# A decoder layer on one core: the swapped half of q and k moves into PSUM, and two projection units get fixed banks

## The chip, the cores and the metric

The kernel runs on one core of a Trainium2 chip. The metric is the device time of one execution in microseconds (us). Five engines work side by side: TensorE (PE, matrix products, which write to PSUM), VectorE (DVE), ScalarE (ACT), GpSimd (POOL) and SyncE (SP, which issues the transfers). Each takes its instructions in the order in which the program gives them, and they wait for each other through semaphores.

## The reference

Four sequences of 512 rows and 512 columns pass through one decoder layer in fp32: causal self-attention with 16 heads of 32 columns and a rotary position code on q and k, a cross-attention with a context of 256 columns, and a gated network with 2048 hidden columns. Each part adds its input and is normalized.

```python
q = _apply_rope((x @ Wq + bq).reshape(B, S, H, D), cos, sin)      # x * cos + x_rot * sin
k = _apply_rope((x @ Wk + bk).reshape(B, S, H, D), cos, sin)
scores = einsum('bshd,bthd->bhst', q, k) / sqrt(D)                # then the causal mask
out = einsum('bhst,bthd->bshd', softmax(scores), v)
x = _layernorm(x + out @ Wo + bo)
x = _layernorm(x + xattn(x, ctx))
x = _layernorm(x + (silu(x @ w_gate.T) * (x @ w_up.T)) @ w_down.T)
```

In x_rot the even and odd columns of a head change places, and one of them its sign. The kernel keeps q and k transposed, so a pair of columns is a pair of partitions.

## The kernel before

The work of the attention is cut into 16 groups of four heads (four groups to a sequence), and each group into 16 slots. In slot t PE makes one tile of scores (`scores`, into one of two halves of `ps`), a piece of a projection, and the transposes of the tile that came three slots before (`transposes`, into `pa`, `pb`, `pc`). DVE masks the scores and takes their maximum (`row_max`, L961), ACT takes the exponentials (`exp`, L758), and DVE and ACT carry the transposes to `pT`. In slot 4 of a group PE weighs the values of the group before (`weighted`, 56 small products).

The projections are units of up to 12 products of 128x512, and all of them go through two banks of PSUM, `pj`. A unit's first product waits until the unit ahead of it in the same bank has been read out (`emptied`). The slot at which a unit starts stands in `units()`, and a list written out by hand (`LAST`) takes the last groups. In a middle group the units are, by the slot at which they start:

- slot 3: q of the group after next, four pieces of three products (slots 3 to 6)
- slot 7: r, four transposes that spread the reciprocals of the softmax sums of the group before over partitions; ACT copies them out with `move_r` (L772)
- slot 8: k of the group after next, three pieces of four products (slots 8 to 10)
- slots 11 and 15: two units of v or of the output projection o

Banks are given out in turn, in the order of the starting slots (`n % 2`), so k follows q in q's bank.

Rotary code, for q and k alike: ACT takes the projection out of PSUM with its bias into `raw` (`project`, L748). DVE changes the places of partition pairs, from `raw` into the single buffer `swp` (`swap`, L945), and multiplies `swp` by the sines in place (`times_sin`, L949). POOL multiplies `raw` by the cosines (`times_cos`, L1194, behind the swap) and adds `swp` (`add`, L1199, which raises `rot_done`). ACT then casts the sum (`qk_hi`, L752), POOL takes the rest of the cast (`split_qk`, L1203), SP stores both. `swap` waits until the addition before has let go of `swp`.

The order of each engine is the order of these loops over slots: what stands at a smaller slot is issued first. In slots 11 and 12 of the second group of a sequence and 2 and 3 of the third POOL also splits the next sequence's input (`split_x`, L1218).

After the attention come the cross-attention and 64 steps of the gated network, which the change does not touch.

Of the kernel before, what the change touches and what calls it, by code (L numbers as in the profile page):

```python
# [18 lines left out]
ALU = mybir.AluOpType  # L19
# [12 lines left out]
TILES = 16  # L32
# [7 lines left out]
SWAP = [i ^ 1 for i in range(32)]  # L40
# [5 lines left out]
GROUPS = B * G  # L46
# [3 lines left out]


ROTATE, ADD, SPLIT_QK = 1, 3, 5
AV, RECIPS, NORMALIZE, SPLIT_O = 20, 23, 25, 26
BEGIN, END = -29, SCORES + 24
SPLIT_W = {(1, 0): (-22, -20), (2, 0): (-8, -8)}
SPLIT_LATE = {(3, 0): 8, ("o", 0): 10, ("o", 1): 12, ("o", 2): 14, ("o", 3): 17}
# [22 lines left out]
          10: [("m", 0)], 11: [("m", 1)], 12: [("m", 2)], 13: [("m", 3)], 14: [("u", 0), ("u", 1)], 15: [("u", 2), ("u", 3)]}  # L79


def units():

    out = []
    for n in range(GROUPS):
        out.append((("q", n), TILES * n - 29, (3, 3, 3, 3)))
        out.append((("k", n), TILES * n - 24, (4, 4, 4)))
        out.append((("r", n), TILES * n + RECIPS, (4,)))
    out.append((("b", 0), 11, (1, 1, 1, 1)))
    for b in range(B):  # L90
        for s in range(ST):
            out.append((("v", ST * b + s), TILES * G * b - 21 + (0, 4, 16, 20)[s], (3, 3, 3, 3)))
            out.append((("o", ST * b + s), TILES * G * b + (75, 79, 91, 95)[s], (3, 3, 3, 3)))
    late = {unit[0] for unit in LAST}
    out = sorted([unit for unit in out if unit[0] not in late], key=lambda unit: unit[1])
    return [unit + (n % 2,) for n, unit in enumerate(out)] + LAST


UNITS = units()
# [1 line left out]
PLACE = {unit[0]: (unit[3], BANKS[unit[3]].index(unit[0])) for unit in UNITS}  # L101
STARTS = {key: start for key, start, counts, _ in UNITS}
ENDS = {key: start + len(counts) - 1 for key, start, counts, _ in UNITS}
# [12 lines left out]
def program(nc, ctx, d, out):  # L116
    def sb(name, shape, dt=F32, on=ctx):
        return on.enter_context(nc.sbuf_tensor(name, shape, dt))

    def sem(name):  # L120
        return ctx.enter_context(nc.semaphore(name))
# [7 lines left out]
    with ExitStack() as first:  # L129
# [5 lines left out]
        cos, sin = sb("cos", [P, S], F32, first), sb("sin", [P, S], F32, first)  # L135
        raw, swp = sb("raw", [P, 2, S], F32, first), sb("swp", [P, S], F32, first)
# [52 lines left out]
    over = [pj[:, 0, :], pj[:, 1, :], pv[:]]  # L189
# [19 lines left out]
    swap_done, sin_done, cos_done, rot_done = (sem(f"{n}_done") for n in ("swap", "sin", "cos", "rot"))  # L209
# [68 lines left out]
    def emptied(eng, key):  # L278

        kind, n = key  # L280
        done = {"q": raw_done[0], "k": raw_done[1], "v": v_done, "b": bo_done, "r": r_done, "o": z_done,
                "c": cqk_moved, "e": e_done, "t": t1lo_done, "a": alo_done, "m": z2_done[0], "u": t2lo_done}[kind]
        eng.wait_ge(done, n + 1)
# [430 lines left out]
    def _(act):  # L714
        def split_w(n, k):

            act.wait_ge(w_in[n], 16)
            if n in ("v", "o"):
                act.copy((wv_hi if n == "v" else wo_hi)[:, k, :], stage[n][:, k * E:(k + 1) * E]).then_inc(w_hi_done[n], 1)
            else:  # L720
                act.copy(w_hi[:, n, :, :, :].rearrange("p a k m -> p (a k m)"), stage[n]).then_inc(w_hi_done[n], 1)

        def split_x(n):

            k = n % KT
            if n < KT:
                act.wait_ge(x0_in[k], 16)
                act.copy(xT_hi[:, k, :], prob[:, k, :]).then_inc(xhi_done, 1)
            else:
                if k == 0:  # L730
                    full(act, ("k", n - 1))
                act.wait_ge(x_in[n % 2], 16 * ((n - KT) // 2 + 1))
                act.copy(xT_hi[:, k, :], x_raw[:, n % 2, :]).then_inc(xhi_done, 1)

        def project(key):
            kind, n = key
            src = over[PLACE[key][0]]
            full(act, key)
            if kind == "v":
                act.copy(vg[n // ST % 2][:, n % ST, :], src).then_inc(v_done, 1)  # L740
            else:
                u = "qk".index(kind)
                if n:
                    act.wait_ge(stored[u], 32 * n)
                else:
                    act.wait_ge(const_in, 48)
                c = 3 * (n % G) + u
                act.activation(raw[:, u, :], src, ACT.Identity, bias=bcol[:, c:c + 1]).then_inc(raw_done[u], 1)  # L748

        def split_qk(n, u):  # L750
            act.wait_ge(rot_done, 2 * n + u + 1)
            act.copy(qk_hi[:, u, :], raw[:, u, :]).then_inc(qkhi_done, 1)  # L752

        def exp(t):
            n, i, s = t // TILES, t % TILES, ROW[t % ST]
            w = (s + 1) * P
            act.wait_ge(max_done, t + 1)
            act.activation(prob[:, t % PROBS, 0:w], prob[:, t % PROBS, 0:w], ACT.Exp, bias=nmax[:, n % 2, i:i + 1], scale=-1.0,  # L758
                           accum_out=rsum[:, n % 2, s, i // ST:i // ST + 1]).then_inc(exp_done, 1)

        def move_a(h):
            if h >= 4:
                act.wait_ge(av_done, h // 4)
            act.wait_ge(t_done, ST * h + 1)
            act.copy(pT[:, h % 4, 0:8 * P].rearrange("p (k u m) -> p u k m", u=2, m=P)[:, 1, :, :],
                     pa[:].rearrange("p (k m) -> p k m", m=P)).then_inc(a_moved, 1)

        def move_r(n):
            full(act, ("r", n))
            if n:  # L770
                act.wait_ge(olo_done, n)
            act.copy(o[:], over[PLACE["r", n][0]]).then_inc(r_done, 1)  # L772

        def layer_norm(n):

            s = n % ST
            act.wait_ge(nmr_done, n + 1)
            act.activation(res[:, s, :], res[:, s, :], ACT.Identity, bias=nmr[:, s:s + 1], scale=rstd[:, s:s + 1]).then_inc(x1_done, 1)
# [9 lines left out]
        def context_move(b, u):  # L788
            filled(act, b, cqk_full, "c", u)
            act.activation(cqk[:, u, :], over[bank(b, "c", u)], ACT.Identity, bias=pbias[:, u:u + 1]).then_inc(cqk_moved, 1)  # L790
# [75 lines left out]
        for t in range(BEGIN, END):  # L866
            if 0 <= t < SCORES:
                exp(t)
            if t % ST == 1 and 0 <= t - 5 < SCORES:
                move_a((t - 5) // ST)  # L870
            for key, start, counts, _ in UNITS:
                if key[0] in "qkv" and t == ENDS[key]:
                    project(key)
            for n in range(GROUPS):
                for u in range(2):
                    if t == ENDS["qk"[u], n] + SPLIT_QK:
                        split_qk(n, u)
                if t == TILES * n + RECIPS + 1:
                    move_r(n)
            for n in range(B * ST):  # L880
                if t == ENDS["o", n] + 5:
                    layer_norm(n)
            for (n, k), (at, _) in SPLIT_W.items():
                if t == at:
                    split_w(n, k)
            for (n, k), at in SPLIT_LATE.items():
                if t == at:
                    split_w(n, k)
            b, at = t // (TILES * G), t % (TILES * G)
            if t >= 0 and b < B - 1 and at in SPLIT_X:  # L890
                split_x(KT * (b + 1) + SPLIT_X.index(at))
            if t == SPLIT_CONTEXT:
                context_half(0)
            for (kind, n), start, counts in CONTEXT:
                if t == ENDS[kind, n] + 1:
                    if kind == "c":
                        context_move(0, n)
                    elif kind in "tau":
                        t_half(0, kind, n)
                if t == ENDS[kind, n] + 2:  # L900
                    if kind == "c":
                        context_cast(0, n)
                    elif kind == "e":
                        energy_exp(0, n)
            if t == FIRST_GU:
                gu_half(0)
            if t == FIRST_DN:
                dn_half(0)
            if t == FIRST_STEP:
                step(0)  # L910
# [9 lines left out]
    def _(dve):  # L920
# [15 lines left out]
        def split_x(k):  # L936

            dve.wait_ge(xhi_done, k + 1)
            dve.tensor_tensor(xT_lo[:, k, :], prob[:, k, :], xT_hi[:, k, :].bitcast(F32), ALU.subtract).then_inc(xlo_done, 1)

        def swap(n, u):
            dve.wait_ge(raw_done[u], n + 1)
            if n or u:
                dve.wait_ge(rot_done, 2 * n + u)
            dve.stream_shuffle(swp[:], raw[:, u, :], SWAP).then_inc(swap_done, 1)  # L945

        def times_sin(n, u):
            dve.wait_ge(swap_done, 2 * n + u + 1)
            dve.tensor_tensor(swp[:], swp[:], sin[:], ALU.mult).then_inc(sin_done, 1)  # L949

        def row_max(t):

# [432 lines left out]
```

## Time and profile before

| what | value |
|---|---|
| runs, median (lowest to highest) | 1029.1 us (1025.57 to 1030.14) |
| profiled execution | 1029.37 us, its span 1027.6 us |
| PE busy | 977.9 us, 95% of the span |
| DVE, ACT, POOL busy | 628.3, 494.0, 352.0 us |
| granted clock of PE, mean | 0.988 |
| chain that ended last | PE 79%, POOL 6%, DVE 5%, issue 4%, ACT 4% |

A span is the time from the first to the last instruction of the program. Matrix products overlap, so PE's busy time is not its load: the distance between the starts of two products tells more. In the timeline, "ps" is a tile of scores, "pj" a projection, "heads" what `move_r` writes.

### The profile page before, as it was taken

The numbers are of one execution on the slowest core, as the hardware profiler recorded it, in microseconds if no ns is written. First come the engines' busy times: TensorE is split into PE (matmuls) and PEld (weight loads), VectorE is DVE, ScalarE is ACT, GpSimd is POOL, SyncE is SP. The second block draws the span as 40 slices with busy tenths as digits, with TensorE's granted clock in tenths as the row PEclk, the third lists the DMA queues.
The fourth block names the chain that finished last, engine by engine and source line by source line (L and its number), as shares of the span: only waits on it lengthen the run. The fifth ranks groups of instructions, "written<-read, shape, count | busy, mean of one in ns | idle before, by whom it ended". The sixth has DMA issues, their size and how long they took to land.

```text
span 1027.6 us, 15734 instructions
## 1 busy us (share of the span) xinstructions
PE 977.9 (95%) x5416; PEld 792.2 (77%) x5416; DVE 628.3 (61%) x1341; ACT 494.0 (48%) x1078; POOL 352.0 (34%) x356
## 2 busy tenths in 40 slices
PE   7879999999998889899999999999999999999997
PEld 5657777777776667688888888888888888888886
DVE  5677787778874787655544475454476444564434
ACT  5576766777774674344432344332444422333332
POOL 2566646655864523222112141111141121131112
PEclk9998999999999999899999999999999999999999
DMA  5976666955765661262221244221244212243201
GB/s 219 245 184 157 172 180 157 247 138 145 217 165 133 185 172 55 93 227 75 88 93 62 92 164 164 71 84 63 92 169 159 92 63 77 83 178 113 93 31 42
DMA packets 45486, 134.53 MB, mean 131 GB/s; under 512 B 5472, under 2 KB 5600, under 8 KB 42720
## 3 DMA queue, kind: packets, MB, share of 16 engines
q1 hardware_dynamic: 45408, 133.52, 42.5%
q8 instruction: 45, 0.74, 0.3%
q14 instruction: 33, 0.27, 0.1%
HBM read 104.14 MB, written 25.17 MB: 126 GB/s over the span
## 4 chain that ended last, share of the span: by engine, by line
PE 79%; POOL 6%; DVE 5%; issue 4%; ACT 4%; DMA 2%; SPq 0%; DVEq 0%; POOLq 0%; ACTq 0%
PE pu L588 17%; PE pg L588 17%; PE pd L588 17%; PE pj L536 10%; PE pj L588 5%; PE pv L579 4%; PE ps L551 2%; ACT prob L758 2%; PE pa L564 2%; PE pb L564 2%; PE pj L594 2%; POOL raw L1194 1%; DVE prob L961 1%; POOL raw L1199 1%; POOL raw L1203 1%
## 5 line engine op out<-in xcount | busy, mean ns | idle before, releaser
L1284 POOL TENSOR_TENSOR g_lo<-gated,g_hi 128x512 fp32r<-128x512 f32 x63 | 81.3, 1290 | 429.3 <-ACT g_hi L849 429.3
L758 ACT ACTIVATE prob<-prob,nmax 128x512 f32<-128x512 f32 (+3 forms) x256 | 143.8, 562 | 109.5 <-DVE nmax L961 109.2
L961 DVE CUSTOM_DVE_ANT_0 prob<-ps,mask 128x512 f32<-128x512 f32 (+3 forms) x256 | 122.6, 484 | 80.2 <-PE ps L551 76.8
L1071 DVE TENSOR_TENSOR dn_lo<-f_raw,dn_hi 128x512 fp32r<-128x512 f32 x63 | 51.2, 812 | 114.3 <-ACT dn_hi L833 114.3
L551 PE MATMUL ps<-ks,qs 128*128 128x256 f32 (+2 forms) x256 | 106.3, 417 | 11.2 <-DVE nmax L961 8.2
L1092 DVE SCALAR_TENSOR_TENSOR half<-th,pg 128x512 f32<-128x512 f32 x63 | 43.2, 686 | 100.5 <-ACT th L840 100.5
L588 PE MATMUL pd<-dn_hi,g_hi 128*128 128x512 f32 x252 | 100.0, 397 | 0.0
L840 ACT ACTIVATE th<-pg 128x512 f32<-128x512 f32 x63 | 37.7, 598 | 127.6 <-PE pg L588 127.6
L588 PE MATMUL pd<-dn_lo,g_hi 128*128 128x512 f32 x252 | 98.4, 390 | 0.0
L588 PE MATMUL pd<-dn_hi,g_lo 128*128 128x512 f32 x252 | 98.1, 389 | 0.0
L849 ACT CAST g_hi<-gated 128x512 fp32r<-128x512 f32 x63 | 39.1, 621 | 118.8 <-DVE gated L1099 118.8
L833 ACT CAST dn_hi<-f_raw 128x512 fp32r<-128x512 f32 x63 | 39.3, 623 | 107.0 <-PE pd L588 107.0
L1063 DVE TENSOR_TENSOR gu_lo<-f_raw,gu_hi 128x1024 fp32r<-128x1024 f32 x64 | 78.4, 1224 | 13.8 <-ACT gu_hi L826 13.8
L1194 POOL TENSOR_TENSOR raw<-raw,cos 128x512 f32<-128x512 f32 x32 | 49.0, 1530 | 91.0 <-DVE swp L945 91.0
L551 PEld LDWEIGHTS ps<-ks,qs 128*128 128x128 f32 x256 | 49.6, 194 | 25.8 <-DVE nmax L961 14.1
L588 PE MATMUL pg<-x2T_hi,gu_hi 128*128 128x512 f32 x252 | 67.6, 390 | 0.0
L588 PE MATMUL pu<-x2T_lo,gu_hi 128*128 128x512 f32 x252 | 67.5, 390 | 0.0
L588 PE MATMUL pg<-x2T_hi,gu_lo 128*128 128x512 f32 x252 | 67.4, 389 | 0.0
L588 PE MATMUL pg<-x2T_lo,gu_hi 128*128 128x512 f32 x252 | 67.4, 389 | 0.0
L588 PE MATMUL pu<-x2T_hi,gu_lo 128*128 128x512 f32 x252 | 67.4, 389 | 0.0
L588 PE MATMUL pu<-x2T_hi,gu_hi 128*128 128x512 f32 x252 | 67.4, 389 | 0.0
L826 ACT CAST gu_hi<-f_raw 128x1024 fp32r<-128x1024 f32 x64 | 66.7, 1042 | 0.0
(198 smaller groups left out, 2237.6 us busy)
## 6 DMA issues: line engine op xcount, KB each, us to landing
f_raw<-in_w_ffn SPq DMA_DIRECT2D x64, 768.0 KB, 4.3
qs<-qk_scratch SPq DMA_DIRECT2D x64, 256.0 KB, 4.7
ks<-qk_scratch SPq DMA_DIRECT2D x60, 256.0 KB, 7.7
qk_scratch<-qk_hi SPq DMA_DIRECT2D x32, 256.0 KB, 2.0
qk_scratch<-raw SPq DMA_DIRECT2D x32, 256.0 KB, 2.0
res<-in_x SPq DMA_DIRECT2D x4, 1024.0 KB, 4.9
x_scratch<-res SPq DMA_DIRECT2D x4, 1024.0 KB, 5.4
x<-x_scratch SPq DMA_DIRECT2D x4, 1024.0 KB, 4.8
```

The lines of the kernel that those rows point to most:

```text
L536: mm = pe.matmul(over[at], *pairs[i], start=i == 0, stop=i == len(pairs) - 1)
L551: pe.matmul(ps[:, t % 2, 0:w], qs[n % 2][:, r, s * P:(s + 1) * P], ks[n % 2][:, r, 0:w], start=True, stop=True).then_inc(s_done, 1)
L564: mm = pe.transpose(dst[:, c:c + P], prob[:, t % PROBS, k * P:(k + 1) * P], ident[:])
L588: mm = pe.matmul(dst, stationary(k)[a], moving(k)[c], start=(first and part == 0 and k == 0), stop=(final and part == 2 and k == n - 1))
L758: act.activation(prob[:, t % PROBS, 0:w], prob[:, t % PROBS, 0:w], ACT.Exp, bias=nmax[:, n % 2, i:i + 1], scale=-1.0, accum_out=rsum[:, n ...
L826: act.copy(gu_hi[:, i % 2, :, :, :].rearrange("p u k m -> p (u k m)"), f_raw[i % NR][:, 0:2 * KT * P]).then_inc(guhi_done, 1)
L961: dve.tensor_tensor_reduce(prob[:, t % PROBS, 0:w], ps[:, t % 2, 0:w], mask[:, S - w:S], -D ** -0.5, 3e38, ALU.add, ALU.min, accum_out=nma ...
L1063: dve.tensor_tensor(gu_lo[:, i % 2, :, :, :].rearrange(flat), f_raw[i % NR][:, 0:2 * KT * P], gu_hi[:, i % 2, :, :, :].rearrange(flat).bit ...
L1071: dve.tensor_tensor(lo, f_raw[i % NR][:, 2 * KT * P:], hi.bitcast(F32), ALU.subtract).then_inc(dnlo_done, 1)
L1092: dve.scalar_tensor_tensor(half[:], th[:], 1.0, gate_bank(i), ALU.add, ALU.mult).then_inc(gate_read, 1)
L1194: pool.tensor_tensor(raw[:, u, :], raw[:, u, :], cos[:], ALU.mult).then_inc(cos_done, 1)
L1284: pool.tensor_tensor(lo, gated[:], hi.bitcast(F32), ALU.subtract).then_inc(glo_done, 1)
```

## The change

In groups 1 to 13 of q and k (`in_bank`) the swap writes the exchanged partitions into the PSUM bank that the projection was read from, and `times_sin` reads them there and writes `swp`. The swap no longer waits for the addition before; `times_sin` does. The bank is given free by `times_sin` and not by `project`. Banks are fixed now: q and b in bank 0, k and r in bank 1, v and o by their starting slot (11 in bank 0, 15 in bank 1). The unit r starts two slots earlier, at slot 5 of the group, and `move_r` follows one slot behind it.

```diff
--- before.py
+++ after.py
@@ -50,7 +50,7 @@
 
 
 ROTATE, ADD, SPLIT_QK = 1, 3, 5
-AV, RECIPS, NORMALIZE, SPLIT_O = 20, 23, 25, 26
+AV, RECIPS, NORMALIZE, SPLIT_O = 20, 21, 25, 26
 BEGIN, END = -29, SCORES + 24
 SPLIT_W = {(1, 0): (-22, -20), (2, 0): (-8, -8)}
 SPLIT_LATE = {(3, 0): 8, ("o", 0): 10, ("o", 1): 12, ("o", 2): 14, ("o", 3): 17}
@@ -79,6 +79,16 @@
           10: [("m", 0)], 11: [("m", 1)], 12: [("m", 2)], 13: [("m", 3)], 14: [("u", 0), ("u", 1)], 15: [("u", 2), ("u", 3)]}
 
 
+def pj_bank(key, start):
+
+    return {"q": 0, "k": 1, "r": 1, "b": 0}.get(key[0], start % TILES // 12)
+
+
+def in_bank(n):
+
+    return 0 < n < GROUPS - 2
+
+
 def units():
 
     out = []
@@ -93,7 +103,7 @@
             out.append((("o", ST * b + s), TILES * G * b + (75, 79, 91, 95)[s], (3, 3, 3, 3)))
     late = {unit[0] for unit in LAST}
     out = sorted([unit for unit in out if unit[0] not in late], key=lambda unit: unit[1])
-    return [unit + (n % 2,) for n, unit in enumerate(out)] + LAST
+    return [unit + (pj_bank(unit[0], unit[1]),) for unit in out] + LAST
 
 
 UNITS = units()
@@ -278,6 +288,9 @@
     def emptied(eng, key):
 
         kind, n = key
+        if kind in "qk" and in_bank(n):
+            eng.wait_ge(sin_done, 2 * n + "qk".index(kind) + 1)
+            return
         done = {"q": raw_done[0], "k": raw_done[1], "v": v_done, "b": bo_done, "r": r_done, "o": z_done,
                 "c": cqk_moved, "e": e_done, "t": t1lo_done, "a": alo_done, "m": z2_done[0], "u": t2lo_done}[kind]
         eng.wait_ge(done, n + 1)
@@ -875,7 +888,7 @@
                 for u in range(2):
                     if t == ENDS["qk"[u], n] + SPLIT_QK:
                         split_qk(n, u)
-                if t == TILES * n + RECIPS + 1:
+                if t == ENDS["r", n] + 1:
                     move_r(n)
             for n in range(B * ST):
                 if t == ENDS["o", n] + 5:
@@ -938,15 +951,21 @@
             dve.wait_ge(xhi_done, k + 1)
             dve.tensor_tensor(xT_lo[:, k, :], prob[:, k, :], xT_hi[:, k, :].bitcast(F32), ALU.subtract).then_inc(xlo_done, 1)
 
+        def swapped(n, u):
+
+            return over[PLACE["qk"[u], n][0]] if in_bank(n) else swp[:]
+
         def swap(n, u):
             dve.wait_ge(raw_done[u], n + 1)
-            if n or u:
+            if not in_bank(n) and n + u:
                 dve.wait_ge(rot_done, 2 * n + u)
-            dve.stream_shuffle(swp[:], raw[:, u, :], SWAP).then_inc(swap_done, 1)
+            dve.stream_shuffle(swapped(n, u), raw[:, u, :], SWAP).then_inc(swap_done, 1)
 
         def times_sin(n, u):
+            if in_bank(n):
+                dve.wait_ge(rot_done, 2 * n + u)
             dve.wait_ge(swap_done, 2 * n + u + 1)
-            dve.tensor_tensor(swp[:], swp[:], sin[:], ALU.mult).then_inc(sin_done, 1)
+            dve.tensor_tensor(swp[:], swapped(n, u), sin[:], ALU.mult).then_inc(sin_done, 1)
 
         def row_max(t):
```

On VectorE, in slots 11 to 14 of the fifth group (k of the group after next; "ISA" is `row_max` and its read of the maximum), before:

```order
L945 STREAM_SHUFFLE swp<-raw 128x512 [waits rot_done,raw_done1]
L961 ISA prob,nmax<-ps,mask 128x512 [waits t_done,s_done]
L961 ISA nmax 128x1
L949 TENSOR_TENSOR swp<-swp,sin 128x512 [waits swap_done]
L961 ISA prob,nmax<-ps,mask 128x384 [waits t_done,s_done]
L961 ISA nmax 128x1
L961 ISA prob,nmax<-ps,mask 128x128 [waits t_done,s_done]
L961 ISA nmax 128x1
```

and now:

```order
L962 STREAM_SHUFFLE pj<-raw 128x512 [waits raw_done1]
L980 ISA prob,nmax<-ps,mask 128x512 [waits t_done,s_done]
L980 ISA nmax 128x1
L968 TENSOR_TENSOR swp<-pj,sin 128x512 [waits swap_done,rot_done]
L980 ISA prob,nmax<-ps,mask 128x384 [waits t_done,s_done]
L980 ISA nmax 128x1
L980 ISA prob,nmax<-ps,mask 128x128 [waits t_done,s_done]
L980 ISA nmax 128x1
```

The order is the same; the swap's output is `pj`, and the wait for `rot_done` has gone from the swap to the product with the sines.

On TensorE, in slots 5 to 8 of the same group (`pj<-xT` is q up to the 128x512 scores, and k behind them; `pj<-ident,rb` is r), before:

```order
L536 MATMUL pj<-xT_lo,w_hi 128x512
L564 MATMUL pb<-ident,prob 128x128
L551 MATMUL ps<-ks,qs 128x256
L536 MATMUL pj<-xT_hi,w_hi 128x512
L536 MATMUL pj<-xT_hi,w_lo 128x512
L536 MATMUL pj<-xT_lo,w_hi 128x512
L564 MATMUL pc<-ident,prob 128x128 x2
L551 MATMUL ps<-ks,qs 128x256
L534 MATMUL pj<-ident,rb 128x128 x4
L564 MATMUL pa<-ident,prob 128x128 x4
L551 MATMUL ps<-ks,qs 128x512
L536 MATMUL pj<-xT_hi,w_hi 128x512
```

and now:

```order
L549 MATMUL pj<-xT_lo,w_hi 128x512
L547 MATMUL pj<-ident,rb 128x128 x4
L577 MATMUL pb<-ident,prob 128x128
L564 MATMUL ps<-ks,qs 128x256
L549 MATMUL pj<-xT_hi,w_hi 128x512
L549 MATMUL pj<-xT_hi,w_lo 128x512
L549 MATMUL pj<-xT_lo,w_hi 128x512
L577 MATMUL pc<-ident,prob 128x128 x2
L564 MATMUL ps<-ks,qs 128x256
L577 MATMUL pa<-ident,prob 128x128 x4
L564 MATMUL ps<-ks,qs 128x512
L549 MATMUL pj<-xT_hi,w_hi 128x512
```

The four transposes of r stand ahead of the last piece of q and no longer between q and k. The last row, k's first product, waited for q's `project` and waits now for `move_r`.

On ScalarE, in slots 6 to 9 of a middle group ("raw" is `project`, "heads" is `move_r`), before:

```order
L748 ACTIVATE raw<-pj,bcol 128x512 [waits stored0,pj_full0]
L758 ACTIVATE prob,rsum<-prob,nmax 128x256 [waits max_done]
L758 ACTIVATE prob,rsum<-prob,nmax 128x512 [waits max_done]
L772 COPY heads<-pj 128x512 [waits olo_done,pj_full1]
L758 ACTIVATE prob,rsum<-prob,nmax 128x384 [waits max_done]
L765 COPY pT<-pa 128x4x128 [waits t_done,av_done]
L758 ACTIVATE prob,rsum<-prob,nmax 128x128 [waits max_done]
L748 ACTIVATE raw<-pj,bcol 128x512 [waits stored1,pj_full0]
```

and now:

```order
L761 ACTIVATE raw<-pj,bcol 128x512 [waits stored0,pj_full0]
L785 COPY heads<-pj 128x512 [waits olo_done,pj_full1]
L771 ACTIVATE prob,rsum<-prob,nmax 128x256 [waits max_done]
L771 ACTIVATE prob,rsum<-prob,nmax 128x512 [waits max_done]
L771 ACTIVATE prob,rsum<-prob,nmax 128x384 [waits max_done]
L778 COPY pT<-pa 128x4x128 [waits t_done,av_done]
L771 ACTIVATE prob,rsum<-prob,nmax 128x128 [waits max_done]
L761 ACTIVATE raw<-pj,bcol 128x512 [waits stored1,pj_full1]
```

`move_r` has moved over two exponentials and follows `project` of q at once.

## Rows read from the trace of the kernel before

**Rows 1.** Busy time by stretch: us, PE, PEld, DVE, ACT, POOL, PEclk, DMA share, GB/s.
```profile
79.20:103.60 24.40, 23.36 (x156) 17.91 (x155) 17.19 (x49) 14.76 (x43) 14.48 (x12) 0.82 0.65 162
...
125.60:147.60 22.00, 21.66 (x168) 17.20 (x166) 16.80 (x50) 15.05 (x44) 10.03 (x9) 1.00 0.65 168
...
169.60:192.70 23.10, 21.78 (x168) 17.07 (x165) 19.18 (x55) 16.43 (x46) 18.93 (x21) 1.00 0.80 219
...
77.60:87.90 10.30, 8.82 (x40) 6.71 (x44) 5.86 (x18) 6.79 (x21) 7.69 (x7) 0.50 0.61 174
```

**Rows 2.** Waits, 79.2 to 303.8 us: total us, times, longest us.
```profile
PE pa L564 <- ACT pT L765: 4.4, 13, 0.9
...
PE ps L551 <- DVE nmax L961: 2.1, 10, 0.2
```

**Rows 3.** Timeline, fifth group, slots 11 and 12 to 15: start us, us, instruction.
```profile
140.77 0.38 PE L564 MATMUL pc<-ident,prob 128*128 128x128 f32 x2
...
140.91 0.37 PE L551 MATMUL ps<-ks,qs 128*128 128x256 f32 x1
...
141.58 0.39 PE L536 MATMUL pj<-wo_hi,oT_lo 128*128 128x512 f32 x1
...
141.81 0.60 PE L564 MATMUL pa<-ident,prob 128*128 128x128 f32 x4
...
143.52 1.30 POOL L1203 TENSOR_TENSOR raw<-raw,qk_hi 128x512 fp32r<-128x512 f32 x1 [0.36 <-ACT qk_hi L752]
...
143.72 1.64 DVE L949 TENSOR_TENSOR swp<-swp,sin 128x512 f32<-128x512 f32 x1
...
145.33 0.38 PE L564 MATMUL pc<-ident,prob 128*128 128x128 f32 x2
...
145.89 0.38 PE L551 MATMUL ps<-ks,qs 128*128 128x256 f32 x1 [0.19 <-DVE nmax L961]
...
146.12 0.46 PE L536 MATMUL pj<-wo_hi,oT_hi 128*128 128x512 f32 x1
...
146.64 0.40 PE L536 MATMUL pj<-wo_hi,oT_lo 128*128 128x512 f32 x1
...
147.20 0.63 PE L564 MATMUL pa<-ident,prob 128*128 128x128 f32 x4 [0.16 <-ACT pT L765]
```

**Rows 4.** By line: ns min/median/max, first and last start, forms.
```profile
L949 DVE TENSOR_TENSOR swp<-swp,sin x32: 687/1431/1774, 14.6 to 346.4; 128x512 f32<-128x512 f32 x32
...
L1194 POOL TENSOR_TENSOR raw<-raw,cos x32: 1277/1705/1792, 14.7 to 346.2; 128x512 f32<-128x512 f32 x32
...
L1003 DVE TENSOR_TENSOR res<-pj,res x12: 673/678/692, 147.3 to 438.8; 128x512 f32<-128x512 f32 x12
...
L945 DVE STREAM_SHUFFLE swp<-raw x32: 717/741/769, 13.8 to 344.0; 128x512 f32<-128x512 f32 x32
...
L772 ACT COPY heads<-pj x16: 562/565/586, 70.5 to 422.4; 128x512 f32<-128x512 f32 x16
```

**Rows 5.** Timeline, fifth group, slots 6 to 8.
```profile
135.53 0.40 PE L536 MATMUL pj<-xT_lo,w_hi 128*128 128x512 f32 x1
...
136.10 0.60 PE L534 MATMUL pj<-ident,rb 128*128 128x128 f32 x4
...
136.42 0.67 ACT L748 ACTIVATE raw<-pj,bcol 128x512 f32<-128x512 f32 x1
136.54 0.60 PE L564 MATMUL pa<-ident,prob 128*128 128x128 f32 x4
...
136.99 0.50 ACT L758 ACTIVATE prob<-prob,nmax 128x256 f32<-128x256 f32 x1
...
137.22 0.43 PE L536 MATMUL pj<-xT_hi,w_hi 128*128 128x512 f32 x1
```

**Rows 6.** Chain of waits, sixth to seventh group: start us, us, what.
```profile
166.82 0.60 POOL raw L1194
...
170.99 1.26 POOL raw L1199
...
174.82 0.63 PE pa L564 x4
```

## The prediction

> **What bounds the kernel now.** I read the table of busy time by stretch first, cut at the starts of the groups of the attention. From the third group on a group takes 22.0 us, with PE busy for 21.66 of them; the seventh (and, alike, the eleventh) takes 23.1, and the third 24.4 at a mean granted clock of 0.82 [rows 1]. So PE sets the pace of the middle groups, and only what makes PE wait can be won or lost. The list of waits names who does that between 79.2 and 303.8 us, which are ten groups: ten waits of a tile of scores for DVE's maximum and thirteen of the transposes into pa for ACT's copy to pT [rows 2]. Ten pairs of them are one pattern, once in each group; the three other waits of pa belong to another.
>
> The timeline shows the pattern in slot 15. In slot 11 the tile of scores starts 140.91 - 140.77 = 0.14 us behind the transposes ahead of it, and in slot 15 the same step takes 145.89 - 145.33 = 0.56: 0.42 lost. From the last product to pa it is 141.81 - 141.58 = 0.23 undisturbed and 147.20 - 146.64 = 0.56 in slot 15: 0.33 lost. Together 0.75 us a group [rows 3]. What comes late is DVE: k's product with the sines starts at 143.72 and takes 1.64, where its shortest case took 0.687. POOL's split runs beside it from 143.52 to 144.82, and 144.82 plus 0.54 is where DVE ends. POOL in turn takes 1.705 in the median for its product with the cosines and 1.277 at best [rows 3, 4]. Two operations whose inputs all lie in SBUF, one on DVE and one on POOL, go one after the other here.
>
> The three other waits of pa come out of POOL's queue. The chain of waits shows it for the seventh group: product with the cosines, two splits of the next sequence's input, addition for k, and behind them the cast, exponentials and pa at 174.82 [rows 6].
>
> **The change part by part.** *Product with the sines out of PSUM.* It then has one input in SBUF and one in PSUM. The row nearest to that is the residual sum of DVE, which has the same kinds of inputs and the same size: 673 to 692 ns in all 12 cases, with a median of 678, where the product with the sines has 1431 [rows 4]. I take 0.69: k's product ends 1.64 - 0.69 = 0.95 earlier, and POOL's cosines behind it take 1.28, 0.43 less. As 0.95 is more than 0.75, both losses of slot 15 go. What is late next there is nothing on DVE; PE runs at its own rate.
>
> *Swap into PSUM.* No DVE operation of the kernel before writes PSUM. From SBUF to SBUF it takes 0.741 [rows 4]. Bounds: 0.68 (as the residual sum, the shortest DVE operation of this size here) and twice today's 1.48. I take 0.74, since reading PSUM has no price in the rows either. Up to about 0.74 + 0.95 - 0.75 = 0.94 it would be free, beyond that every us is paid in slot 15.
>
> *Wait moved from the swap to the sines.* In the middle groups the addition for q is long over when k's swap comes, so it costs and gives nothing there.
>
> *Bank held until the sines.* The unit in slot 15 shares k's bank. Its first product starts at 146.12, and even today's late product of the sines ends at 145.36 [rows 3]; the unit in slot 11 has longer. I cost it at nothing, with 0.76 us of cover.
>
> *r two slots earlier, and k behind r in bank 1.* This is the part that costs. Today k's first product waits for q's `project`: that ends at 136.42 + 0.67 = 137.09, and k starts at 137.22, 0.13 later, which is just when PE gets there [rows 5]. Now it waits for `move_r`, which ACT issues behind `project`. The four transposes (136.54 - 136.10 = 0.44) stand ahead of q's last piece, so q ends at 135.53 + 0.44 + 0.40 = 136.37, still before 136.42: `project` does not move. `move_r` can follow it by 0.57, as the exponential does now at 136.99, and takes 0.565: ready at 137.56, k at 137.69 or so [rows 4, 5]. PE's sum up to k is unchanged, since the transposes only change places, so k is late by 0.47; with the next instruction starting only at the end of the one before it would be 0.57. I take 0.49. Queued behind that product are all of PE's later scores and transposes. The pattern holds in groups 1 to 11, eleven times. Bounds: 0 (if ACT gets through sooner) and 0.57.
>
> *Sum.* Of the ten groups with a loss in slot 15, two (the sixth and the tenth) run into POOL's chain, where a gain in slot 15 only lengthens the wait at pa. For the eight others: 8 x (0.49 - 0.75) = -2.1 us. The chain itself is shorter by the 0.43 of POOL's cosines, four times: in the first group, which runs into a wait of the same kind, and towards the third, seventh and eleventh. There the 0.49 of slot 8 pushes k and with it the chain, but q's product with the sines, shorter by about 0.74 (1.431 - 0.69) [rows 4], lets DVE's maxima and so ACT's instructions between come sooner; I let these two cancel. 4 x -0.43 = -1.7. Together -3.8 us. Against the profiled execution's 1029.4 that is 1025.6 us; the median of the runs shown, 1029.1, is 0.3 lower than that execution, so the sum is about 0.35% below it. Everything from the thirteenth group on stays: the two last groups of q and k keep the old swap, their units stand in the list written by hand.
>
> **The rivals.** *k does not wait for r.* If ACT's copy is out before PE gets to k, the gain of slot 15 is whole: 8 x 0.75 = 6.0, POOL's 1.7, and some 0.3 in each of three chains, where nothing pushes k: 8.6 us, 1020.8. For it: PE's lead over ACT is not the same in every group. Against: k starts 0.13 behind `project` now, with no room.
>
> *The other side: the swap into PSUM is slow and slot 8 stays.* Place: k's swap in slot 11, ahead of the maximum that slot 15 waits for. If it takes 0.74 + 0.95 = 1.69 or more, nothing is won in slot 15, and eleven waits of 0.49 are paid: 1029.4 + 5.4 = 1034.8. It decides from about 0.94 + 0.49 = 1.43 on, where a middle group gives nothing. For it: no row shows a DVE write into PSUM. Against: rows with PSUM on the reading side cost nothing more.
>
> *The clock.* PE got half its clock (0.50, the 1.2 GHz level) from 77.6 to 87.9, behind the waits that end the second group; the third group took 24.4 us, and 23.1 is what a group with the same chain takes at full clock [rows 1]. Where slot 15 no longer spreads PE's waits, they come in one piece in front of pa in the third group, and in the first groups too, where PE has no unit of v or o. A stretch more at half clock costs at least 24.4 - 23.1 = 1.3 us and, were all its 10.3 us dense work, about 5; I price it at 3: 1028.6. By the Trainium skill ("TensorE: Matmul & The Clock Gate", "HAM oscillation — how this bites in real kernels") PE that waits for data falls back to the half clock and begins its next work cold. The trace agrees with that in the one stretch at 0.50. In the other direction the stretch may go, for 1.3 less.
>
> *The change doesn't do what it says.* DVE and POOL still go one after the other, and `move_r` comes in time: about 1029.
>
> **How the numbers follow.** Forecast 45%, with a range of its own of 1022.5 to 1028.5. k not waiting 25%. The slow swap 12%. The clock 10%. No effect 8%. The bounds of the unknown costs reach from 1019.5 (k not waiting and no stretch at half clock) to 1034.8; leaving out a tenth at each end I take 1019 to 1032. A change of 0.5%, 5.1 us, is about what a measurement of this kernel can tell from none. Faster by more: the 25% of the second case and a third of the forecast's 45%, 0.40. Within: the rest of the forecast, the clock and no effect, 0.47 (a little of the clock's share lies beyond). Slower by more: the slow swap and that rest, 0.13.
>
> **What would show it.** In the changed kernel's timeline: k's product with the sines near 0.69 us in slot 12, whatever POOL does; POOL's cosines near 1.28; a swap near 0.74; no wait of ps and pa in slot 15; k's first product 0.13 behind `move_r` and about half a us behind its place; a middle group near 21.7 us against 22.0. Wrong would be a swap well over 0.9, a first product of v or o that waits for the sines, or a second stretch at a clock of 0.50 in the middle groups.

## The result, and the profile after

The changed kernel takes 1023.15 us (median of 8 runs, 1022.02 to 1025.83). The kernel before took 1028.51 beside it (8 runs), 5.4 us more; the ratio on record is 0.9952, with a 95% interval from 0.9938 to 0.9965: about 0.5% less. The profiled execution took 1023.05 us, its span is 1021.3 against 1027.6.

The table of busy time by stretch of the kernel after, cut like [rows 1], now the third, fifth and seventh group (columns as there):

```profile
78.40:101.50 23.10, 21.10 (x158) 16.55 (x156) 15.23 (x49) 15.72 (x45) 14.95 (x13) 0.93 0.68 168
...
123.10:144.70 21.60, 21.35 (x168) 17.22 (x166) 15.27 (x50) 15.09 (x43) 9.60 (x9) 1.00 0.69 171
...
166.20:188.80 22.60, 21.52 (x166) 17.11 (x165) 18.01 (x55) 16.92 (x47) 18.54 (x21) 1.00 0.78 216
```

A middle group takes 21.6 us instead of 22.0. DVE is busy 15.27 instead of 16.80 us in it, 1.53 less, and POOL 9.60 instead of 10.03. The group gains only a quarter of what DVE does: part of DVE's time ran beside PE and was not paid, and slot 8 takes about half a us back, as shown below.

The waits of the kernel after, 78.4 to 297.8 us, the counterpart of [rows 2] (columns: total us, times, longest us):

```profile
PEld pj L549 <- ACT heads L785: 5.9, 10, 0.8
...
PE pa L577 <- ACT pT L778: 3.2, 3, 1.6
PE pj L549 <- ACT heads L785: 2.7, 10, 0.4
...
PEld ps L564 <- DVE nmax L980: 0.2, 1, 0.2
```

The ten pairs in slot 15 are gone: pa waits for pT three times now and not thirteen times, and `ps` no longer stands in PE's list. In their place stands a new wait, ten times: k's first product (`pj`) for what `move_r` writes (`heads`). The rows of PEld tell of the weight load ahead of the same product, so the 5.9 and the 2.7 are not to be added. The three waits of pa that are left are those of the third, seventh and eleventh group.

The operations that the change touches, by line, in the kernel after (ns min/median/max, first and last start, forms), to be held against [rows 4]:

```profile
L968 DVE TENSOR_TENSOR swp<-pj,sin x26: 684/686/692, 26.3 to 294.4; 128x512 f32<-128x512 f32 x26
...
L968 DVE TENSOR_TENSOR swp<-swp,sin x6: 689/840/1776, 15.1 to 339.0; 128x512 f32<-128x512 f32 x6
...
L962 DVE STREAM_SHUFFLE pj<-raw x26: 682/690/691, 25.5 to 293.1; 128x512 f32<-128x512 f32 x26
...
L1213 POOL TENSOR_TENSOR raw<-raw,cos x32: 1277/1298/1791, 15.2 to 338.7; 128x512 f32<-128x512 f32 x32
```

All 26 products that read PSUM lie within 8 ns of each other. The six of the first and the two last groups, which still have both inputs in SBUF, still reach 1776. POOL's product with the cosines has 1298 in the median, where it had 1705.

Slots 12 to 15 of the fifth group in the timeline of the kernel after, the counterpart of [rows 3] (start us, us, instruction):

```profile
140.95 1.30 POOL L1222 TENSOR_TENSOR raw<-raw,qk_hi 128x512 fp32r<-128x512 f32 x1 [0.64 <-ACT qk_hi L765]
...
141.28 0.69 DVE L968 TENSOR_TENSOR swp<-pj,sin 128x512 f32<-128x512 f32 x1
141.88 0.55 DVE L980 CUSTOM_DVE_ANT_0 prob<-ps,mask 128x384 f32<-128x384 f32 x1
...
142.20 1.31 POOL L1213 TENSOR_TENSOR raw<-raw,cos 128x512 f32<-128x512 f32 x1
...
143.28 0.38 PE L577 MATMUL pc<-ident,prob 128*128 128x128 f32 x2
...
143.42 0.37 PE L564 MATMUL ps<-ks,qs 128*128 128x256 f32 x1
143.62 0.40 PE L549 MATMUL pj<-wo_hi,oT_hi 128*128 128x512 f32 x1
...
144.09 0.40 PE L549 MATMUL pj<-wo_hi,oT_lo 128*128 128x512 f32 x1
...
144.32 0.60 PE L577 MATMUL pa<-ident,prob 128*128 128x128 f32 x4
```

The product with the sines starts 0.33 us after POOL's split, in [rows 3] it was 0.20, and takes 0.69 all the same. From the transposes to the scores it is 143.42 - 143.28 = 0.14, from the last product to pa 144.32 - 144.09 = 0.23: both are the undisturbed distances of slot 11 before.

The same group, slots 6 to 8, the counterpart of [rows 5]:

```profile
133.93 0.67 ACT L761 ACTIVATE raw<-pj,bcol 128x512 f32<-128x512 f32 x1
134.40 0.48 PE L564 MATMUL ps<-ks,qs 128*128 128x512 f32 x1
134.50 0.57 ACT L785 COPY heads<-pj 128x512 f32<-128x512 f32 x1
...
135.13 0.50 PE L549 MATMUL pj<-xT_hi,w_hi 128*128 128x512 f32 x1 [0.25 <-ACT heads L785]
135.46 0.39 PE L549 MATMUL pj<-xT_hi,w_lo 128*128 128x512 f32 x1
```

`move_r` follows `project` by 0.57 and ends at 134.50 + 0.57 = 135.07; k starts 0.06 behind that. PE would have come to k at about 134.71, 0.31 behind the scores, as it does where nothing is waited for. So k is 0.42 late; the next product comes 0.33 behind it instead of 0.23, which makes 0.52.

Where the 6.3 us between the two spans lie is told by the distances between the first scores of neighbouring groups, read off the two timelines:

| group | before | after | difference |
|---|---|---|---|
| 1st | 23.78 | 23.02 | -0.76 |
| 2nd | 22.15 | 21.44 | -0.71 |
| 3rd | 24.40 | 23.14 | -1.26 |
| 4th to 6th, 8th to 10th, 12th | 21.97 to 22.05 | 21.57 to 21.60 | -0.37 to -0.48, together -2.89 |
| 7th and 11th | 23.09, 23.09 | 22.58, 22.59 | -1.01 |
| 13th and 14th | 30.24, 30.31 | 29.14, 31.57 | -1.10 and +1.26 |
| 15th, and 16th to the end of its last scores | 20.56, 25.01 | 20.57, 25.02 | +0.02 |

Together that is -6.45. The first scores start 0.59 later in this execution (33.91 against 33.32), and 0.4 less lies behind the last scores of the attention; -6.45 + 0.59 - 0.4 is the 6.3 again.

The thirteenth and fourteenth group show what the clock does to such a table. The windows of the kernel before over these two groups, and then those of the kernel after:

```profile
303.80:334.00 30.20, 26.22 (x182) 21.04 (x180) 15.32 (x47) 17.03 (x46) 13.25 (x11) 0.94 0.52 132
334.00:364.40 30.40, 25.19 (x182) 20.04 (x180) 24.60 (x73) 20.66 (x55) 14.51 (x15) 1.00 0.61 171
```

```profile
297.60:326.70 29.10, 25.88 (x182) 20.81 (x181) 15.55 (x48) 16.92 (x45) 13.41 (x11) 0.96 0.54 137
326.70:358.30 31.60, 26.89 (x179) 21.57 (x178) 24.27 (x72) 20.68 (x55) 14.54 (x15) 0.93 0.59 163
...
343.00:348.40 5.40, 3.76 (x25) 3.02 (x24) 3.92 (x13) 5.20 (x15) 2.74 (x3) 1.00 0.53 205
...
348.40:351.80 3.40, 3.40 (x12) 2.68 (x10) 2.24 (x9) 1.35 (x5) 0.00 (x0) 0.50 0.00 0
```

The granted clock is 0.93 in the fourteenth group of the kernel after and was 1.00 there before: a stretch of 3.4 us at the half clock (0.50, the 1.2 GHz level) has come, from 348.4 on. Right ahead of it, from 343.0, PE was busy for only 3.76 of 5.4 us, at full clock. The change touches nothing in that group.

### The profile page after: what moved, and what is told of

It is laid out like the page before. It is cut to its first block, busy times and chain, and to the rows that moved or that the text cites. A ratio compares the mean times of both kernels' runs of the same rounds, so it can differ in the third digit from the quotient of the medians.

```text
span 1021.3 us, 15734 instructions
## 1 busy us (share of the span) xinstructions
PE 975.0 (95%) x5416; PEld 793.0 (78%) x5416; DVE 609.5 (60%) x1341; ACT 497.0 (49%) x1078; POOL 346.6 (34%) x356
## 4 chain that ended last, share of the span: by engine, by line
PE 81%; POOL 6%; ACT 4%; DVE 4%; issue 3%; DMA 2%; SPq 0%; POOLq 0%; DVEq 0%; ACTq 0%
PE pg L601 17%; PE pu L601 17%; PE pd L601 17%; PE pj L549 12%; PE pj L601 5%; PE pv L592 4%; PE ps L564 3%; PE pb L577 2%; PE pa L577 2%; PE pj L607 2%; ACT prob L771 1%; POOL raw L1213 1%; DVE prob L980 1%; POOL raw L1218 1%; POOL raw L1222 1%
## 5 line engine op out<-in xcount | busy, mean ns | idle before, releaser
L1213 POOL TENSOR_TENSOR raw<-raw,cos 128x512 f32<-128x512 f32 x32 | 43.0, 1345 | 89.8 <-DVE pj L962 63.6
```

Of the source, the lines that this page charges most:

```text
L1213: pool.tensor_tensor(raw[:, u, :], raw[:, u, :], cos[:], ALU.mult).then_inc(cos_done, 1)
```

## The experiments

Each was timed against the kernel before on the same chip. That kernel took 1029.36 us beside the first four runs and 1028.88 beside the last three, which ran on another chip, so differences of a few tenths between runs are not read. A group here is a middle one, the fourth to the twelfth, unless it is named. The theory was the prediction's own: taking the product with the sines out of SBUF frees slot 15; k then waits in slot 8 for `move_r`; the rest of the loss comes from POOL's queue in the third, seventh and eleventh group. The rivals: the gain comes from the moved wait or from the new places of the units alone; the waits of pa come from slot 15 and not from POOL.

**Banks and r alone.** The swap stays in SBUF; banks and slots are those of the changed kernel.

```diff
 def in_bank(n):
 
-    return 0 < n < GROUPS - 2
+    return False
```

> The fixed banks and the early unit r are kept, the swap writes its SBUF buffer again and waits for the addition, as before the change. Theory (the gain is the product with the sines reading PSUM; banks and r only cost): the product takes 1.42 to 1.64 us in the middle groups again, slot 15 loses about 0.8 us again, and k's first product is still some 0.5 us late in slot 8; a middle group takes 22.0 + 0.5 = 22.5 us, the whole 1028.5 + 11 x 0.5 = 1034. Rival (the gain came from the banks and the early r, since k no longer waits for q in q's bank): slot 15 is free of loss, about 1023.

It took 1033.06 us (1031.65 to 1034.32), ratio 1.0036 (1.0023 to 1.0050). The window of its fifth group, its waits from 79 to 300 us, and its line of the product with the sines:

```profile
126.90:149.20 22.30, 21.84 (x167) 17.19 (x165) 16.68 (x50) 15.06 (x44) 9.97 (x9) 1.00 0.70 166
...
PE pa L577 <- ACT pT L778: 4.9, 13, 0.9
PE pj L549 <- ACT heads L785: 2.7, 10, 0.5
...
L968 DVE TENSOR_TENSOR swp<-swp,sin x32: 689/1443/1771, 14.7 to 349.6; 128x512 f32<-128x512 f32 x32
```

The product with the sines is back at 1443 ns and the thirteen waits of pa are back, and the wait of k is there as well: this half of the change is a loss of 22.30 - 21.98 = 0.32 us a group, less than the 0.5 expected. Eleven of them would be 3.5 of the 3.7 us by which this kernel is behind the one before. The gain is the swap's alone.

**The swap alone.** r in slot 7 and the banks in turn, as before; swap and sines as in the changed kernel.

```diff
-AV, RECIPS, NORMALIZE, SPLIT_O = 20, 21, 25, 26
+AV, RECIPS, NORMALIZE, SPLIT_O = 20, 23, 25, 26
...
-    return [unit + (pj_bank(unit[0], unit[1]),) for unit in out] + LAST
+    return [unit + (n % 2,) for n, unit in enumerate(out)] + LAST
```

> The swap goes into PSUM, but the banks are given out in turn and r starts at slot 7, as before the change. Theory: slot 15 loses nothing, but k shares q's bank and now waits for q's product with the sines, which ends about 1.9 us behind q's projection; k's first product is late by about 1.9 us in every middle group, and a middle group takes 22.0 - 0.8 + 1.9 = 23.1 us: about 1028.5 + 11 = 1040. Rival (a bank held longer costs nothing, the banks need not have been moved): a middle group takes 21.2 us and the whole about 1020.

It took 1039.80 us (1037.38 to 1040.16), ratio 1.0097 (1.0083 to 1.0111). The window of its fifth group and its wait of `pj`, 79 to 300 us:

```profile
129.20:152.20 23.00, 21.30 (x166) 17.12 (x165) 15.25 (x50) 14.99 (x43) 9.56 (x9) 1.00 0.65 161
...
PE pj L549 <- DVE swp L968: 15.3, 9, 1.7
```

Slot 15 is free of waits here too, but k follows q in q's bank, and that bank is now held until q's product with the sines. A group takes 23.0 - 21.06 = 1.9 us more than one with nothing waited for (21.06, in the next run). The two halves of the change thus belong together: the swap wins and needs the bank, and the bank for k costs the wait for `move_r`.

**r ahead of q.** ACT reads r out ahead of `project` of q, since r is in PSUM first.

```diff
+                for n in range(GROUPS):
+                    if t == ENDS["r", n] + 1:
+                        move_r(n)
                 for key, start, counts, _ in UNITS:
                     if key[0] in "qkv" and t == ENDS[key]:
                         project(key)
...
-                if t == ENDS["r", n] + 1:
-                    move_r(n)
```

> As the changed kernel, but ScalarE issues the copy of r ahead of q's projection, where it stands behind it now. Theory (k's first product waits for that copy, and the 0.5 us of slot 8 are lost time of TensorE): the copy ends 0.5 us sooner, k starts at its place, a middle group takes 21.6 - 0.5 = 21.1 us, and with ten or eleven groups the whole takes 1018 us. Rival (q's projection, now 0.57 later, pushes q's swap, the maxima behind it and so the scores): the wait moves to the scores of slots 9 to 11, and the time stays at 1023.

It took 1019.03 us (1018.40 to 1020.54), ratio 0.9903 (0.9889 to 0.9916). Windows of its fifth and seventh group, and its waits from 79 to 300 us:

```profile
122.30:143.40 21.10, 21.10 (x168) 17.25 (x166) 15.06 (x50) 15.24 (x45) 9.61 (x9) 1.00 0.72 175
164.40:186.80 22.40, 21.29 (x168) 17.18 (x166) 17.79 (x55) 16.67 (x47) 18.51 (x21) 1.00 0.83 217
...
PE pa L577 <- ACT pT L778: 4.9, 3, 2.7
```

A group takes 21.06 us (from first scores to first scores), 0.52 less than in the changed kernel, and PE has no gap left: it is busy for all of it. k's wait was the price of the new bank, and it was in the order of two ACT instructions. The three waits of pa grew from 3.2 to 4.9 us in all: where PE comes sooner, POOL's queue is waited for longer. So the seventh and the eleventh group gained only 0.23 each. From the fourth to the twelfth group it is 196.24 - 192.14 = 4.1 us less together, which is what the run gained over the changed kernel.

**The old wait.** The swap waits again for the addition before, which it no longer needs.

```diff
-            if not in_bank(n) and n + u:
+            if n + u:
```

> As the changed kernel, but the swap into PSUM also waits for the addition before it, as it did before the change. Theory (the gain is in the reading of PSUM, not in the wait): in the middle groups the addition is long over, groups stay at 21.6 us, and only the first group gets VectorE's wait of 2.3 us back, part of which TensorE feels: 1023 to 1024. Rival (the gain is the wait that was moved): the groups go back to 22.0 us and the whole to 1028.

It took 1023.08 us (1021.60 to 1025.47), ratio 0.9945 (0.9932 to 0.9959), as the changed kernel. The window of its fifth group, the one wait of DVE that is new, 33 to 57 us, and PE's scores behind it:

```profile
123.00:144.60 21.60, 21.35 (x167) 17.18 (x166) 15.28 (x51) 15.08 (x43) 9.59 (x9) 1.00 0.71 171
...
DVE pj L962 <- POOL raw L1218: 3.0, 1, 3.0
...
52.75 0.39 PE L564 MATMUL ps<-ks,qs 128*128 128x256 f32 x1 [0.74 <-DVE nmax L980]
```

The wait comes back once, in the first group. PE's scores behind it wait 0.74 us there, for a maximum that stands behind the late swap, and the first group takes 23.14 us against 23.02. The early groups of this run have one stretch at the half clock where the changed kernel's has three, so an effect of some tenths there can't be told. In the middle groups (21.6 us) the wait is worth nothing.

**POOL's splits later.** The first two splits of the next sequence's input, which stand in the queue in slots 11 and 12 of a sequence's second group, move to slots 13 and 14.

```diff
-SPLIT_X = (27, 28, 34, 35)
+SPLIT_X = (29, 30, 34, 35)
```

> As the changed kernel, but the first two splits of the next sequence's input stand at slots 13 and 14 of the second group of a sequence instead of 11 and 12, so GpSimd makes k's addition ahead of them. Theory (the waits of pa in slot 3 of the third, seventh and eleventh group come out of GpSimd's queue, where the two splits of 1.28 us stand between k's cosines and k's addition): the waits of 1.9, 1.0 and 1.0 us go, the seventh and eleventh group take 21.6 us like the others, and the whole about 1019.5. Rival (ScalarE's own queue holds pa up, or the later loads of the input become the wait): the groups stay at 22.6 us and the whole at 1023.

It took 1018.56 us (1016.85 to 1019.82), ratio 0.9899 (0.9883 to 0.9915). The window of its seventh group (in its list of waits from 79 to 294 us there is no row of pa any more):

```profile
164.40:186.00 21.60, 21.35 (x168) 17.21 (x166) 18.27 (x55) 17.95 (x48) 18.58 (x21) 1.00 0.84 222
...
PE pj L549 <- ACT heads L785: 2.7, 10, 0.5
```

The seventh group takes as long as any other, 21.58 us, the eleventh too, and the third 21.34 instead of 23.14. So the three waits of pa are not a part of slot 15. The edit moves ACT's two casts of the input (`xT_hi`) along with POOL's splits, so the times alone don't tell which of the two engines held pa. The timeline of the changed kernel, in the sixth and seventh group, does:

```profile
163.77 1.30 POOL L1213 TENSOR_TENSOR raw<-raw,cos 128x512 f32<-128x512 f32 x1
165.03 2.54 POOL L1237 TENSOR_TENSOR xT_lo<-x_raw,xT_hi 128x512 fp32r<-128x512 f32 x2
167.53 1.29 POOL L1218 TENSOR_TENSOR raw<-raw,swp 128x512 f32<-128x512 f32 x1
...
168.85 0.62 ACT L765 CAST qk_hi<-raw 128x512 fp32r<-128x512 f32 x1 [2.39 <-POOL raw L1218]
...
171.40 0.63 PE L577 MATMUL pa<-ident,prob 128*128 128x128 f32 x4 [0.82 <-ACT pT L778]
```

ACT's two casts had ended at 164.29, and ACT stood idle for 2.39 us until POOL, behind its two splits, had made k's addition. It is POOL's queue, as the chain in [rows 6] had it.

**Both.** The r of the third experiment and the splits of the one above.

> The copy of r ahead of q's projection and the two splits behind k's addition, both at once. Theory: the two losses lie in different slots and add up; against the kernel with the copy alone (1019.0 us) the waits of 2.9, 1.3 and 1.3 us go, of which the later loads of the input may give some back: all middle groups at 21.1 us and the whole at 1014 to 1016. Rival (the second edit's gain is taken back by a wait for the later loads): 1018 to 1019.

It took 1012.74 us (1011.79 to 1013.18), ratio 0.9842 (0.9828 to 0.9855): the best of all, 10.4 us below the changed kernel and below the 1014 to 1016 that were expected. Windows of its fifth and seventh group, and what is left of its waits of pa:

```profile
119.80:140.90 21.10, 21.10 (x167) 17.25 (x166) 15.03 (x50) 15.24 (x44) 9.62 (x9) 1.00 0.73 175
162.00:183.00 21.00, 21.00 (x166) 17.15 (x165) 18.32 (x55) 17.65 (x49) 18.48 (x21) 1.00 0.84 225
...
PE pa L577 <- ACT pT L778: 0.2, 1, 0.2
```

Every group from the fourth to the twelfth takes 21.06 us, and PE is busy throughout. Alone the two edits gave 4.1 and 4.6; together they give 1.7 more. The fourth to the twelfth group hold 0.6 of that, which is what the first edit alone had given back at pa in the seventh and eleventh. The rest lies in the early and the last groups, where the stretches at the half clock differ from run to run, and was not taken apart.

**Both, the later splits later still.** The third and fourth split move by a slot as well.

```diff
-SPLIT_X = (29, 30, 34, 35)
+SPLIT_X = (29, 30, 35, 36)
```

> As the kernel with both edits, with the last two splits of the input one slot later as well (slots 3 and 4 of the third group). Theory: if the later loads hold up ScalarE's cast of the input in slot 2, one slot more takes that wait away and the time falls by up to 1 us against both edits; if they do not, q's pieces of the next sequence, which need the splits in slots 5 and 6, wait for GpSimd and the time rises by up to 3 us. Rival: no difference.

It took 1015.34 us (1015.24 to 1019.62), ratio 0.9879 (0.9859 to 0.9899), worse than the run above. The window of its seventh group and the wait that is new:

```profile
161.50:183.80 22.30, 21.29 (x167) 17.06 (x165) 17.59 (x55) 18.04 (x49) 18.68 (x21) 1.00 0.83 218
...
PE pj L549 <- POOL xT_lo L1238: 2.0, 2, 1.0
```

Now the splits themselves come too late: a piece of the next sequence's q wants what POOL writes (`xT_lo`), and the seventh and eleventh group take 22.33 us again. The room for these splits ends between the two tables.

## Why the prediction was right, and where it missed

The forecast was 1025.6 us; it came to 1023.15. The mechanism is the one that it named. The term of slot 15 was too small, the first group and the chains towards the seventh and eleventh gave more than was counted, and the chain towards the third gave next to nothing; a gain and a loss by the clock, which the sum did not count, nearly cancel.

*Product with the sines, POOL's cosines.* Forecast 0.69 and 1.28, measured 0.686 and 1.298. The Trainium skill ("SBUF — State Buffer", "Who interferes with whom") says that a DVE instruction with two inputs in SBUF contends with a GpSimd one that reads SBUF, and that one with a single such input, outside the two-port modes, does not. The traces agree on both sides: 1431 before and 1443 in the run with the swap in SBUF, 686 where one input lies in PSUM, with POOL's split running beside it.

*Slot 15.* That its waits go was right; the size of the term was not. The step that failed added up two places, 0.42 ahead of the scores and 0.33 ahead of pa, and took 0.75 a group. The distances between groups say 21.98 - 21.06 = 0.92, since with nothing waited for a group takes 21.06. The two places left out what lies between them: behind a late start the products are themselves further apart, the first from the scores by 146.12 - 145.89 = 0.23 in [rows 3] against 143.62 - 143.42 = 0.20 after, the last from the first by 0.52 against 0.47. That makes 0.83. Read from scores to scores, the last two steps of the fifth group take 1.46 and 1.69 us before and 1.03 and 1.26 in the run with r ahead of q: 0.86 of the 0.92 lies there, 0.03 in slots 5 to 8, and the rest in hundredths. With the unit of slot 8 late by half a us, the same loss was smaller: 22.30 - 21.06 - 0.52 = 0.72 in the run with the banks alone.

*Slot 8.* Forecast 0.49, measured 0.52, from the very order that was named: `project`, 0.57 later `move_r`, then k. The parts differ: k starts 0.06 behind `move_r` and not 0.13, and the product after it loses another 0.10. That the delay stays once in each group was right.

*Net of a middle group.* Forecast -0.26, measured -0.40: 0.92 instead of 0.75, less 0.52 instead of 0.49. In the fourth, fifth, eighth, ninth and twelfth group this makes -1.98 instead of -1.3.

*The chains.* That a gain in slot 15 of the sixth group goes into the wait at pa held; the chain's own term was a little small. The place in the kernel before, to be held against the cosines at 163.77 and pa at 171.40 above:

```profile
166.77 1.73 POOL L1194 TENSOR_TENSOR raw<-raw,cos 128x512 f32<-128x512 f32 x1
...
174.82 0.63 PE L564 MATMUL pa<-ident,prob 128*128 128x128 f32 x4 [0.92 <-ACT pT L765]
```

Counted from the first scores of the sixth group (147.58 before, 144.68 after), pa comes after 27.24 us before and 26.72 after: 0.52 sooner, where the forecast had 0.43. POOL's product with the cosines gives 0.43 of it, 1.73 against 1.30; POOL's split of q ahead of it starts 0.11 sooner in the group. So the two effects that were let cancel left 0.1. What PE won in the sixth group, 0.44, only brought it to that wait sooner; the wait became 0.1 shorter (0.82 instead of 0.92), since the chain won a little more. In the run with r ahead of q, where PE wins another 0.52 in the sixth group and pa comes only 0.18 sooner, the same wait grew to 1.11. For the sixth and seventh group together the forecast was -0.43 - 0.26 = -0.69; measured is -0.95, and for the tenth and eleventh -0.98. That is 0.1 from the chain and the rest from the term of slot 15 in the seventh and eleventh.

*Where the rest of the miss lies.* The first three groups gave 0.76 + 0.71 + 1.26 = 2.73 us, where the forecast had 0.43 for the first and 0.43 + 0.26 for the third, 1.12. That 1.6 is the largest piece of the 2.5 us between forecast and measurement, and most of it is the clock. The second and third group together gave 1.97. Up to pa of the third group only 0.04 of that had come (from the second group's first scores 26.97 us before, 26.93 after); 1.92 lies behind it, and these are windows there, the first 3.83 us of it before and all of it after:

```profile
84.07:87.90 3.83, 3.83 (x23) 2.98 (x27) 2.06 (x4) 2.59 (x8) 2.52 (x2) 0.51 0.96 252
```

```profile
83.90:101.50 17.60, 17.16 (x142) 13.76 (x143) 12.48 (x39) 12.80 (x37) 10.78 (x9) 1.00 0.74 176
```

From pa on the seventh group, at full clock in both kernels, gave 17.86 - 17.43 = 0.43. What the third gave beyond that, 1.5 us, goes with the 3.83 us at the half clock that the kernel before had there. In the fourteenth group the kernel after lost 1.26 by a stretch of its own. That the two nearly cancel is luck: without the second the forecast would have missed by more. What the second group won by itself, 0.71, went into the wait at pa in the third, which grew from 0.57 to 1.56 us, by the very rule that the prediction gives for the sixth and tenth. The 0.43 that POOL's chain should have given towards the third is not seen there; stretches at the half clock lie in that part of both kernels, so why was not settled.

*Swap into PSUM.* Forecast 0.74, with bounds of 0.68 and 1.48; measured 0.690, which is 0.05 less than from SBUF to SBUF. No wait of PE for it stands in the list, so the difference shows nowhere in PE's time.

*Bank held, wait moved.* Both were costed at nothing in the middle groups, and both were nothing there: no product of v or o waits for the sines, and with the old wait a group takes 21.6 us as without.

*The rivals.* k does wait, so 1020.8 did not come; the run with r ahead of q shows about what it would have been, 1019.03. The slow swap fell with 0.690. Its turning point was misreckoned: a middle group gives nothing once slot 15 loses 0.75 - 0.49 = 0.26 of its gain, at a swap of 0.94 + 0.26 = 1.20 and not 1.43. The clock did what its rival feared at one place and the opposite at another. In the third group the mean granted clock rose from 0.82 to 0.93, and the stretch at 0.50 from 77.6 to 87.9 became one from 58.3 to 61.7, in the second group, and one from 78.7 to 82.2; the forecast had named this as a chance, at 1.3 us. In the fourteenth group a stretch came. The trace before has more than the one stretch that the prediction speaks of; another lies from 33.2 to 36.7. Neither change is shown to come from the edit: the stretches lie elsewhere in each run's profile (in the run with the old wait the early part has one, from 82.3 on, and the run with r ahead of q has one from 48.7 on).

## What to carry to other kernels

When two engines read the same memory and one of them shows a median of twice its shortest case, look for a buffer of the slower one that can lie in the other memory; the price is then how long that buffer's bank is held, and who is next in it. Read what a wait costs from the distance between repeating groups, with and without it, and not from the two instructions at which it is seen. And where a unit waits for the second of two ACT instructions in a row, look whether its own could go first: here that was worth 4.1 us, against 5.4 for the whole change.

## What the runs showed of the hardware

- A DVE shuffle of 128x512 fp32 from SBUF into PSUM takes 690 ns, into SBUF 741 ([rows 4]); a write to PSUM was not dearer, for which the forecast had left room up to 1.48 us. Why it is cheaper was not looked into. A second buffer in SBUF for the swapped halves was not tried; the product with the sines would still have both inputs in SBUF.
- The stretches at half clock do not lie at the same places in kernels that differ in one line. In the one from 348.4 on PE was busy for all of the 3.4 us at 0.50, and ahead of it for 3.76 of 5.4 us at 1.00, as the windows above show. The times of two groups say what a change is worth only where both have a granted clock of 1.00.
